# A fused patch/text embedding, bidirectional Mamba and mixture-of-experts block: the residual goes through TensorE and ScalarE, the first norm's scaling goes to ScalarE

## The chip, the cores and the metric

The kernel runs on one core of one Trainium2 chip. The metric is the device time of one execution in microseconds. The engines are TensorE (PE in the rows; PEld is its weight load), VectorE (DVE), ScalarE (ACT), GpSimd (POOL) and SyncE (SP, which only issues DMAs here). They run side by side, each through its own list of instructions in order, and wait for each other through semaphores.

## What is computed

64 samples of 48 tokens, each token of 192 features: 16 image patches that are normed and projected, and 32 text tokens that are embedded. Two residual steps follow. What matters here is the first:

```python
h = concatenate([tok(x), txt(...)], axis=1)           # 64 x 48 x 192
x1 = layernorm(h)                                      # "the first norm"
xp = x1 @ bm_in_w.T + bm_in_b ; x_f, x_b = split(xp)
mo = (mamba(x_f) + flip(mamba(flip(x_b)))) @ bm_out_w.T + bm_out_b
h  = h + layernorm(mo + x1) * ln_g + ln_b              # mo + x1: "the residual"
h  = h + moe(layernorm(h))                             # 8 experts, 2 per token
```

The norm of a token is `(h - mean) * rstd`. Written as a scale and a shift it is `h * rstd + (-mean * rstd)`.

## The kernel before

**Two phases.** The Mamba phase takes the first 1,368 us of the profiled execution, the experts' phase the rest. The change lies in the Mamba phase alone.

**Chunks, directions, units.** The 64 samples go in 8 chunks of 8 samples, that is of 384 tokens, held as 3 tiles of 128 tokens. The Mamba state has 384 channels (3 tiles of 128) times 16 state values; a *unit* is one channel tile with four state values, so each direction has 12 units and each chunk 24, numbered 0 to 23 (0 to 11 forward, 12 to 23 backward). For each unit GpSimd multiplies the input into a ring buffer (L646), ScalarE writes the decay factors as exponentials into one of two PSUM tiles (the *decay* step, L630 and L633, once for each half of the unit), VectorE runs the recurrence in PSUM (the scan, L657) and multiplies the result by C into the ring (L659), again in two halves, and TensorE sums the ring with an identity matmul into `py` (the *sum* step, L669, with L672 at each fourth unit). The decay of half i of unit w+1 waits until the multiply of half i of unit w is over, since both use the same PSUM tile.

**The order.** All other work of a chunk is put by hand between the units. The function `plan` makes one list of steps for all engines: *slot* w holds unit w and after it what the tables FRONT, DIR, BACK, KEEP and FETCH put there. Every engine walks the same list and carries out the steps that it has a function for. In slot w ScalarE first does the decay of unit w+1, then the evacuation `y_out` if one is due, then the steps of the slot in the order DIR, BACK, KEEP, FETCH, FRONT. VectorE does the scans of unit w and then its own steps of the slot. FRONT works on the next chunk (c+1), BACK on the one before (c-1); DIR does the projections and the step sizes of a direction. A wait by one engine for a step that stands later in another engine's list therefore stops all that stands behind it.

**The steps around the change**, with the slots of a chunk in which they stand:

- `x1` (slot 9, FRONT): VectorE (`dve_x1`, L436) writes the normed tokens of the next chunk into `x1_new`, three instructions of 128x192, one a token tile. It follows VectorE's `steps` (L588, L592, L594). In slot 10 TensorE transposes `x1_new` (`pe_xT`, L444). In slot 8 of the next chunk ScalarE copies it to `x1` (`act_keep`, L305), which is what the residual reads.
- `out01` (slot 2, BACK): TensorE projects token tiles 0 and 1 of the previous chunk into the PSUM tile `pq` (`pe_out`, L704), and adds the bias row with a one-row matmul (L705). `out2` (slot 4) does tile 2, once `pq` has been read.
- `out01_add` (slot 3) and `out2_add` (slot 5): VectorE adds `x1` to `pq` into `h2` (`dve_out`, L715). Right behind the second it takes the statistics of `h2` (`dve_stat`, L720 and L725).
- In slot 4 ScalarE's `y_out` (L682) for the first channel tile waits for the end of `out2`, since it writes over what `out2` reads, and TensorE's sum of unit 4 waits for that `y_out`.
- In slot 5 ScalarE does `dt01_out` (DIR): two evacuations of TensorE's `dt01` (L562), an absolute value (L567) and an exponential (L569).

Chunks 2 to 5 are the body of a loop on every engine; 0, 1, 6 and 7 are written out. BACK stands in chunks 1 to 7 and, for the last chunk, in an epilogue behind the units; FRONT stands in chunks 0 to 6, and its steps for chunk 0 in a prologue.

Of the kernel before, what the change touches and what calls it, by code (L numbers as in the profile page):

```python
# [72 lines left out]
def build_mamba(nc, a, dram, ident, logits, sem):  # L73

    with ExitStack() as ctx:
        def sb(name, shape, dt=F32):

            return ctx.enter_context(nc.sbuf_tensor(name, shape, dt))
# [47 lines left out]
        hst = sb("hst", [128, NT, 6])  # L126
        hmv = sb("hmv", [128, NT, 2])
        hrs = sb("hrs", [128, 2, NT])
        h_new = sb("h_new", [128, NT, D])
        x1_new = sb("x1_new", [128, NT, D])  # L130
        xT = sb("xT", [KH + 1, 2, CB, L])
# [66 lines left out]
        hb_next_ok = sem("h_taken")  # L198
        hb_ok = sem("h_kept")
        x1_ok = sem("x1_kept")  # L200
        full = [sem(f"front{i}_filled") for i in range(2)]
        free = [sem(f"front{i}_freed") for i in range(2)]
        qfull = sem("back_filled")
# [86 lines left out]
        def pool_keep(gp, c):  # L290

            gp.wait_ge(fv.sem, fv.after("x1", c))
            wait(gp, hb_ok, c)
            gp.tensor_tensor(hb_next[:], h_new[:], ln_b[:].unsqueeze(1).to_broadcast([128, NT, D]), ALU.add).then_inc(hb_next_ok, 1)

# [4 lines left out]
            gp.tensor_copy(hb[:], hb_next[:]).then_inc(hb_ok, 1)  # L300

        def act_keep(act, c):
            act.wait_ge(fv.sem, fv.after("x1", c))
            wait(act, qfree, QJ * (c - 1) + 2)
            act.activation(x1[:], x1_new[:], ACT.Copy).then_inc(x1_ok, 1)  # L305

# [81 lines left out]
        def dve_embed(v, c):  # L388
# [3 lines left out]
            v.scalar_tensor_tensor(img_t[:], proj_sum[:], pneg[:], pq[:, 0:D], ALU.mult, ALU.add).then_inc(img_sb, 1)  # L392
            v.wait_ge(img_sb, c + 1)
            v.wait_ge(fa.sem, fa.after("rsp", c))
            wait(v, fv.sem, fv.after("x1", c - 1))
            wait(v, hb_next_ok, c)
            v.scalar_tensor_tensor(h_new[:, 0, :], img_t[:], prs[:, 1:2], proj_bias[:], ALU.mult, ALU.add).then_inc(fv.sem, 1)
            v.wait_ge(fa.sem, fa.after("lin", c))
# [30 lines left out]
        def dve_x1(v, c):  # L429
            v.wait_ge(fa.sem, fa.after("rsh", c))  # L430
            v.wait_ge(fv.sem, fv.after("haggr", c))
            wait(v, x1_ok, c)
            if not isinstance(c, int) or c > 0:
                wait(v, full[JOB["xT1"][0]], nfull[JOB["xT1"][0]] * (c - 1) + JOB["xT1"][1] + 1)
            for t in range(NT):
                o = v.tensor_scalar(x1_new[:, t, :], h_new[:, t, :], hmv[:, t, 0:1], hrs[:, 1, t:t + 1], ALU.subtract, ALU.mult)  # L436
            o.then_inc(fv.sem, 1)

        def pe_xT(pe, c):
            pe.wait_ge(fv.sem, fv.after("x1", c))  # L440
            for k in range(2):
                p = job_start(pe, f"xT{k}", c)
                for t in range(NT):
                    mm = pe.transpose(p[0:KH, 128 * t:128 * t + 128], x1_new[:, t, k * KH:(k + 1) * KH], ident[:])  # L444
                mm.then_inc(jsem(f"xT{k}", "full"), 1)
# [251 lines left out]
        def pe_out(pe, c, tiles):  # L697

            pe.wait_ge(gated, NC * (2 * c + 2))
            wait(pe, qfree, QJ * c + tiles[0] // 2)  # L700
            for t in tiles:
                at = D * (t % 2)
                for i in range(2 * NC):
                    pe.matmul(pq[:, at:at + D], yg[:, i // NC, i % NC, 128 * t:128 * t + 128], w2t[:, i % NC, :], start=(i == 0), stop=False)  # L704
                mm = pe.matmul(pq[:, at:at + D], ones[0:1, :], outb[:], start=False, stop=True)  # L705
            mm.then_inc(qfull, 1)

        def dve_out(v, c, tiles):

            if tiles[0] == 0:  # L710
                v.wait_ge(x1_ok, c + 1)
                wait(v, h2_out, 16 * c)
            v.wait_ge(qfull, QJ * c + tiles[0] // 2 + 1)
            n = len(tiles)
            v.tensor_tensor(h2[:, tiles[0]:tiles[0] + n, :], pq[:, 0:n * D].rearrange("p (t k) -> p t k", k=D), x1[:, tiles[0]:tiles[0] + n, :], ALU.add).then_inc(qfree, 1)  # L715

        def dve_stat(v, c):
            v.wait_ge(qfree, QJ * c + 2)
# [393 lines left out]
        def _(act):  # L1112
# [16 lines left out]
                "plus": act_plus,  # L1129
                "decay": act_decay,  # L1130
                "y_out": lambda e, c, k: act_y(e, c, *k),
                "rs": lambda e, c, k: act_rs(e, c),
                "rs3": lambda e, c, k: act_rs3(e, c),
                "x3T0_out": lambda e, c, k: act_x3T(e, c, 0),
# [3 lines left out]
        @block.vector  # L1138
        def _(v):
            dve_setup(v)  # L1140
            program(v, {
                "phase": lambda e, c, k: dve_patch_stats(e, c),
                "turns": lambda e, c, k: whole_turns(e, c) if at_start(c) else None,
                "reduce": lambda e, c, k: dve_reduce(e, c),
                "embed": lambda e, c, k: dve_embed(e, c),
                "x1": lambda e, c, k: dve_x1(e, c),
                "steps": dve_steps,
                "scan": dve_scan,
                "out01_add": lambda e, c, k: dve_out(e, c, (0, 1)),
                "out2_add": lambda e, c, k: (dve_out(e, c, (2,)), dve_stat(e, c)),  # L1150
                "h2_norm": lambda e, c, k: scale_h2(e, c) if at_end(c) else None,
                "h2": lambda e, c, k: gain_h2(e, c) if at_end(c) else None,
                "stat3": lambda e, c, k: dve_stat3(e, c),
                "x3": lambda e, c, k: norm_x3(e, c) if at_end(c) else None,
                "logits": lambda e, c, k: dve_router(e, c),
            })
# [585 lines left out]
```

## Time and profile before

| | us |
|---|---|
| median of 3 runs | 1819.27 |
| lowest and highest | 1818.51, 1820.23 |
| the profiled execution | 1820.93 |
| its span, from the first to the last instruction | 1819.1 |
| busy in the span: TensorE | 1500.2 |
| VectorE | 1354.8 |
| GpSimd | 1084.0 |
| ScalarE | 887.0 |

A row of the order of time reads: start in us, duration, engine, line and operation, tiles written and read, and with xN that N instructions of a line are taken together; in square brackets the idle time of the engine just before, and what ended it. TensorE's fp32 matmuls appear as two records each, so x12 is six matmuls. A row of a group of instructions reads: line, engine, operation, tiles, shape and count, then the sum of busy time and the mean in ns of one, then the idle time before them and what ended it.

### The profile page before, as it was taken

To read this page: it belongs to the slowest core of one execution; us is meant where nothing else is said; L and a number is where in the kernel's file an instruction comes from. 1 tells how busy PE (TensorE), PEld (TensorE's weight loads), DVE (VectorE), ACT (ScalarE), POOL (GpSimd) and SP (SyncE) were. 2 spreads that over 40 slices of the span, in tenths; PEclk is the share of its full clock that TensorE was granted. 3 is DMA by queue.
4 is the path that set the end of the run, shared out by engine and by line. 5 is a ranking of instruction groups with operands and counts; after the bars stand their busy time and mean duration, and the time that the engine had idled before them with its cause. 6 is when DMAs were issued, how large, how long until landed. Compare 5 with 4: busy or idle time off the path is not lost. (4 is left out here: it accounts for less than half of the span.)

```text
span 1819.1 us, 20878 instructions
## 1 busy us (share of the span) xinstructions
PE 1500.2 (82%) x5318; PEld 890.1 (49%) x5319; DVE 1354.8 (74%) x1620; ACT 887.0 (49%) x1960; POOL 1084.0 (60%) x638
## 2 busy tenths in 40 slices
PE   5867887789688888968888896898562999999997
PEld 3434454445345444534444453454341666666665
DVE  4299899999989999999999999999967222222222
ACT  2455656566575656566565556665520222222222
POOL 2375776887677678667767776767821233333332
PEclk8788998989889898988998898899885999999999
DMA  3403122240322133032213304123106433333332
GB/s 90 161 21 142 46 103 75 101 147 19 128 71 104 61 111 135 15 145 70 104 53 119 131 19 145 45 105 122 33 13 214 136 86 84 93 84 85 91 86 53
DMA packets 60432, 165.77 MB, mean 91 GB/s; under 512 B 17086, under 2 KB 29100, under 8 KB 60364
## 3 DMA queue, kind: packets, MB, share of 16 engines
q1 hardware_dynamic: 48220, 148.91, 23.9%
q0 software_dynamic: 12144, 16.13, 4.9%
q8 instruction: 21, 0.34, 0.1%
q14 instruction: 47, 0.39, 0.1%
HBM read 152.98 MB, written 12.03 MB: 91 GB/s over the span
## 5 line engine op out<-in xcount | busy, mean ns | idle before, releaser
L646 POOL TENSOR_TENSOR ring<-dtu,brep 128x1536 f32<-128x1536 f32 x192 | 661.1, 3446 | 238.1 <-DVE states L657 194.9
L669 PE MATMUL py<-ring,ident 128*128 128x384 f32 x1536 | 613.8, 548 | 163.9 <-ACT yg L682 112.7
L657 DVE TENSOR_TENSOR_SCAN states<-states,ring 128x768 f32<-128x768 f32 x384 | 673.7, 1754 | 46.3 <-ACT states L633 33.3
L669 PEld LDWEIGHTS py<-ring,ident 128*128 128x128 f32 x1536 | 314.1, 212 | 438.4 <-issue 135.1
L633 ACT ACTIVATE states<-dt_,aneg 128x376 f32<-128x376 f32 x768 | 406.2, 560 | 0.0
L659 DVE TENSOR_TENSOR ring<-states,crep 128x768 f32<-128x768 f32 x384 | 367.6, 957 | 13.2
L630 ACT ACTIVATE states<-zero_cols 128x16 f32<-128x16 f32 x384 | 70.5, 184 | 437.3 <-DVE ring L659 432.1
L1388 DVE COPY yidx<-place 128x1 int32 (+1 forms) x56 | 8.5, 154 | 242.5 <-DMA out_tokens<-ys,yidx 242.4
L1315 POOL DMA_INDIRECT xs<-x_scratch,yidx x56 | 55.6, 992 | 216.7 <-DVE yweight L1394 145.5
L1342 PE MATMUL gu<-w,xsT 128*128 x440 | 154.6, 495 | 5.6 <-issue 5.0
L468 PE MATMUL pf<-xT,wxz 97*128 97x384 f32 (+1 forms) x384 | 146.4, 520 | 9.6 <-ACT zs L483 8.9
L1353 ACT ACTIVATE act_g<-gu 128x768 f32<-128x768 f32 x55 | 44.6, 810 | 190.7 <-PE gu L1347 190.7
L1404 POOL DMA_INDIRECT out_tokens<-ys,yidx x55 | 87.3, 1587 | 75.2 <-issue 42.7
L493 PE MATMUL pf<-xc,tap_diag 128*128 128x384 f32 x384 | 130.6, 488 | 0.0
L1376 PE MATMUL yps<-wd,hidT 128*128 x660 | 116.6, 326 | 1.0 <-ACT hidT L1370 1.0
L641 POOL TENSOR_TENSOR dtu<-dt_,u 128x384 f32<-128x384 f32 x48 | 49.1, 1023 | 113.4 <-DVE dt_ L594 113.4
L1342 PEld LDWEIGHTS gu<-w,xsT 128*128 128x128 f32 x440 | 80.2, 192 | 65.7 <-issue 62.7
L468 PEld LDWEIGHTS pf<-xT,wxz 97*128 97x128 f32 (+1 forms) x384 | 76.1, 204 | 72.0 <-ACT zs L483 17.5
L1376 PEld LDWEIGHTS yps<-wd,hidT 128*128 128x128 f32 x660 | 106.0, 190 | 1.6 <-issue 1.6
L493 PEld LDWEIGHTS pf<-xc,tap_diag 128*128 128x128 f32 x384 | 72.3, 188 | 52.7 <-issue 0.2
L1370 ACT ACTIVATE hidT<-hps 128x768 f32<-128x768 f32 x55 | 44.6, 810 | 103.6 <-PE hps L1364 103.6
L1347 PE MATMUL gu<-rest,xsT 64*128 64x256 f32 (+1 forms) x440 | 85.9, 508 | 0.0
(226 smaller groups left out, 1566.4 us busy)
## 6 DMA issues: line engine op xcount, KB each, us to landing
brep<-b_c_rows SPq DMA_DIRECT2D x64, 768.0 KB, 4.1
crep<-b_c_rows SPq DMA_DIRECT2D x64, 768.0 KB, 5.9
rest<-in_w_rest SPq DMA_DIRECT2D x55, 384.0 KB, 3.2
w<-in_w SPq DMA_DIRECT2D x8, 768.0 KB, 7.5
wd<-in_wd SPq DMA_DIRECT2D x8, 576.0 KB, 7.9
ptok<-in_p_tok SPq DMA_DIRECT2D x8, 384.0 KB, 3.1
pT<-in_p_T SPq DMA_DIRECT2D x8, 384.0 KB, 3.9
out_tokens<-h SPq DMA_DIRECT2D x8, 288.0 KB, 2.2
```

The costliest lines, as they stand in the source:

```text
L468: mm = pe.matmul(p[:, 0:T], wxz[0:rows, d, k, 128 * o:128 * o + 128], xT[0:rows, k].rearrange("p b l -> p (b l)"), start=(k == 0), stop=(k ...
L493: mm = pe.matmul(p[:, 0:T], tap_diag[:, o, k, :], xc[:, o, :, at:at + L], start=(k == 0), stop=(k == KC))
L630: act.activation(start, zero_cols[:].unsqueeze(2), ACT.Copy)
L633: op = act.activation(x0[:, k, :, lo:lo + L - 1], src, ACT.Exp, scale=aneg[:, o, n:n + 1])
L646: gp.tensor_tensor(ring[:, w % NRING], dtu[:, d, o, :].unsqueeze(1).to_broadcast([128, GN, T]), brep[:, ng], ALU.mult).then_inc(dbu_ok, 1)
L657: v.tensor_tensor_scan(h_in, h_in, x_in, 0.0, ALU.mult, ALU.add).then_inc(scan_ok, 1)
L659: v.tensor_tensor(x, h, half_of(crep[:, ng], i), ALU.mult).then_inc(hc_ok, 1)
L669: mm = pe.matmul(py[:, 0:T], ident[:], ring[:, w % NRING, i, :], start=(ng == 0 and i == 0), stop=False)
L1342: pe.matmul(gate_up[i][:, lo:hi], xsT[:, b, 0, :], w13[:, bass.ds(e, 1), HF * i + lo:HF * i + hi].rearrange("p a n -> p (a n)"), start=Tru ...
L1347: mm = pe.matmul(gate_up[i][:, lo:hi], xsT[rows, b, 1, :], rest[rows, b, lo:hi], start=False, stop=True)
L1376: mm = pe.matmul(yps[:, 0:D], hidT[:, b, 128 * k:128 * k + 128], wd[:, bass.ds(e, 1), k, :].rearrange("p a n -> p (a n)"), start=(k == 0), ...
L1404: gp.indirect_dma_start(dram["out"], bass.IndirectOffsetOnAxis(ap=yidx[:, r:r + 1], axis=0), ys[:, b, :], None, compute_op=ALU.add).then_i ...
```

## The change

VectorE's addition of `x1` goes away. TensorE multiplies `x1` by the identity into the same accumulation in `pq`, one more matmul for each token tile, and ScalarE copies `pq` to `h2` (`act_out`); the steps keep their slots. VectorE's step `x1` shrinks to one instruction of 128x3 that makes the shift `-mean * rstd`, and ScalarE writes `x1_new` with three activations that take the scale and the shift per token (`act_x1`). A new semaphore `x1_done` tells that `x1_new` is written. The diff, cut where a line only replaces one semaphore by the other:

```diff
@@ VectorE @@
         def dve_x1(v, c):
             v.wait_ge(fa.sem, fa.after("rsh", c))
             v.wait_ge(fv.sem, fv.after("haggr", c))
-            wait(v, x1_ok, c)
+            wait(v, x1_done, c)
+            v.scalar_tensor_tensor(hshift[:], hmv[:, :, 0], -1.0, hrs[:, 1, :], ALU.mult, ALU.mult).then_inc(fv.sem, 1)
+
+        def act_x1(act, c):
+            act.wait_ge(fv.sem, fv.after("x1", c))
+            wait(act, x1_ok, c)
             if not isinstance(c, int) or c > 0:
-                wait(v, full[JOB["xT1"][0]], nfull[JOB["xT1"][0]] * (c - 1) + JOB["xT1"][1] + 1)
+                wait(act, full[JOB["xT1"][0]], nfull[JOB["xT1"][0]] * (c - 1) + JOB["xT1"][1] + 1)
             for t in range(NT):
-                o = v.tensor_scalar(x1_new[:, t, :], h_new[:, t, :], hmv[:, t, 0:1], hrs[:, 1, t:t + 1], ALU.subtract, ALU.mult)
-            o.then_inc(fv.sem, 1)
+                o = act.activation(x1_new[:, t, :], h_new[:, t, :], ACT.Identity, scale=hrs[:, 1, t:t + 1], bias=hshift[:, t:t + 1])
+            o.then_inc(x1_done, 1)
 
         def pe_xT(pe, c):
-            pe.wait_ge(fv.sem, fv.after("x1", c))
+            pe.wait_ge(x1_done, c + 1)
...
         def pe_out(pe, c, tiles):
 
             pe.wait_ge(gated, NC * (2 * c + 2))
+            pe.wait_ge(x1_ok, c + 1)
             wait(pe, qfree, QJ * c + tiles[0] // 2)
             for t in tiles:
                 at = D * (t % 2)
                 for i in range(2 * NC):
                     pe.matmul(pq[:, at:at + D], yg[:, i // NC, i % NC, 128 * t:128 * t + 128], w2t[:, i % NC, :], start=(i == 0), stop=False)
+                pe.matmul(pq[:, at:at + D], ident[:], x1[:, t, :], start=False, stop=False)
                 mm = pe.matmul(pq[:, at:at + D], ones[0:1, :], outb[:], start=False, stop=True)
             mm.then_inc(qfull, 1)
 
-        def dve_out(v, c, tiles):
+        def act_out(act, c, tiles):
 
             if tiles[0] == 0:
-                v.wait_ge(x1_ok, c + 1)
-                wait(v, h2_out, 16 * c)
-            v.wait_ge(qfull, QJ * c + tiles[0] // 2 + 1)
+                wait(act, h2_out, 16 * c)
+            act.wait_ge(qfull, QJ * c + tiles[0] // 2 + 1)
             n = len(tiles)
-            v.tensor_tensor(h2[:, tiles[0]:tiles[0] + n, :], pq[:, 0:n * D].rearrange("p (t k) -> p t k", k=D), x1[:, tiles[0]:tiles[0] + n, :], ALU.add).then_inc(qfree, 1)
+            act.activation(h2[:, tiles[0]:tiles[0] + n, :].rearrange("p t k -> p (t k)"), pq[:, 0:n * D], ACT.Copy).then_inc(qfree, 1)
 
         def dve_stat(v, c):
             v.wait_ge(qfree, QJ * c + 2)
...
@@ ScalarE's steps @@
                 "y_out": lambda e, c, k: act_y(e, c, *k),
+                "out01_add": lambda e, c, k: act_out(e, c, (0, 1)),
+                "out2_add": lambda e, c, k: act_out(e, c, (2,)),
+                "x1": lambda e, c, k: act_x1(e, c),
@@ VectorE's steps @@
-                "out01_add": lambda e, c, k: dve_out(e, c, (0, 1)),
-                "out2_add": lambda e, c, k: (dve_out(e, c, (2,)), dve_stat(e, c)),
+                "out2_add": lambda e, c, k: dve_stat(e, c),
```

Where the instructions stand is shown at three places of the loop's body. In the rows `h<-pq` is the write of `h2`, `states<-dt_` the decay, `dtu` and `ea` are `dt01_out`, `qst` and `qmv` the statistics; the words behind "waits" are the semaphores.

VectorE at the end of slot 5, before:

```order
L657 SCALAR_TENSOR_TENSOR states<-states,ring 128x768 [waits decay_ready]
L659 TENSOR_TENSOR ring<-states,crep 128x768 [waits scan_done]
L715 TENSOR_TENSOR h<-pq,x 128x192 [waits back_filled]
L720 BN_STATS qst<-h 128x6 [waits back_freed]
L720 BN_STATS qst<-h 128x6 x2
L725 BN_AGGR qmv<-qst 128x2 [waits back_dve]
```

VectorE at the same place, now:

```order
L665 SCALAR_TENSOR_TENSOR states<-states,ring 128x768 [waits decay_ready]
L667 TENSOR_TENSOR ring<-states,crep 128x768 [waits scan_done]
L729 BN_STATS qst<-h 128x6 [waits back_freed]
L729 BN_STATS qst<-h 128x6 x2
L734 BN_AGGR qmv<-qst 128x2 [waits back_dve]
```

The addition is gone, and `back_freed`, which the statistics wait for, is now raised by ScalarE.

ScalarE in slot 5, from the decay of unit 6 to that of unit 7, before:

```order
L630 ACTIVATE states<-zero_cols 128x16 [waits hc_ready]
L633 ACTIVATE states<-dt_,aneg 128x8x47 x2
L562 ACTIVATE dtu<-pf,dtb 128x384 [waits front0_filled,dir_act,dbu_ready]
L562 ACTIVATE dtu<-pf,dtb 128x384 [waits front1_filled]
L567 ACTIVATE ea<-dtu 128x768 [waits front1_freed,front0_freed]
L569 ACTIVATE ea<-ea 128x768 [waits dir_act]
L630 ACTIVATE states<-zero_cols 128x16 [waits hc_ready,dir_dve]
```

ScalarE in slot 5, now:

```order
L638 ACTIVATE states<-zero_cols 128x16 [waits hc_ready]
L641 ACTIVATE states<-dt_,aneg 128x8x47 x2
L570 ACTIVATE dtu<-pf,dtb 128x384 [waits front0_filled,dir_act,dbu_ready]
L570 ACTIVATE dtu<-pf,dtb 128x384 [waits front1_filled]
L575 ACTIVATE ea<-dtu 128x768 [waits front1_freed,front0_freed]
L577 ACTIVATE ea<-ea 128x768 [waits dir_act]
L724 ACTIVATE h<-pq 128x192 [waits back_filled]
L638 ACTIVATE states<-zero_cols 128x16 [waits hc_ready,dir_dve]
```

The copy stands behind all of `dt01_out`, in front of the decay of unit 7.

VectorE in slot 9, before:

```order
L594 TENSOR_TENSOR dt_<-dt_,ea 128x1152 [waits dir_dve]
L436 TENSOR_SCALAR x_new<-h_new,hmv,hrs 128x192 [waits x1_kept,front1_filled,front_dve,front_act]
L436 TENSOR_SCALAR x_new<-h_new,hmv,hrs 128x192 x2
L657 SCALAR_TENSOR_TENSOR states<-states,ring 128x768 [waits decay_ready,c_spread2,dbu_ready]
L659 TENSOR_TENSOR ring<-states,crep 128x768 [waits scan_done]
```

ScalarE in slot 9, now:

```order
L641 ACTIVATE states<-dt_,aneg 128x8x47 x2
L491 ACTIVATE zs<-pf 128x384 [waits front1_filled,y_gated]
L491 ACTIVATE zs<-pf 128x384 [waits front0_filled]
L444 ACTIVATE x_new<-h_new,hshift,hrs 128x192 [waits front1_filled,x1_kept,front_dve]
L444 ACTIVATE x_new<-h_new,hshift,hrs 128x192 x2
L638 ACTIVATE states<-zero_cols 128x16 [waits hc_ready,dir_dve]
```

The three writes of `x1_new` now stand on ScalarE behind its two evacuations of slot 9, in front of the decay of unit 11; on VectorE one instruction of 128x3 has taken their place.

## Rows read from the trace of the kernel before

**Rows 1.** The page: busy time of each engine, share of the span, instructions.

```profile
PE 1500.2 (82%) x5318; PEld 890.1 (49%) x5319; DVE 1354.8 (74%) x1620; ACT 887.0 (49%) x1960; POOL 1084.0 (60%) x638
```

**Rows 2.** Who waited for whom, 200 to 1300 us: total us, times, longest.

```profile
DVE states L657 <- ACT states L633: 27.4, 21, 2.3
...
ACT yg L682 <- PE pq L705: 6.8, 4, 3.3
```

**Rows 3.** Groups of instructions on VectorE, by shape, 0 to 1400 us.

```profile
L436 DVE TENSOR_SCALAR x_new<-h_new,hmv,hrs 128x192 f32<-128x192 f32 x24 | 12.4, 571 | 0.7 <-ACT hrs L427 0.7
L715 DVE TENSOR_TENSOR h<-pq,x 128x384 f32<-128x384 f32 x8 | 4.4, 550 | 11.4 <-PE pq L705 11.4
L715 DVE TENSOR_TENSOR h<-pq,x 128x192 f32<-128x192 f32 x8 | 2.8, 349 | 2.9 <-PE pq L705 2.9
...
L326 DVE TENSOR_SCALAR pneg<-pmv 128x1 f32<-128x1 f32 x8 | 1.2, 154 | 0.3
```

**Rows 4.** VectorE in order of time, end of slot 5 of chunk 4.

```profile
766.86 0.35 DVE L715 TENSOR_TENSOR h<-pq,x 128x192 f32<-128x192 f32 x1
767.24 0.88 DVE L720 BATCH_NORM_STATS2 qst<-h 128x6 f32<-128x192 f32 x3
...
768.61 1.77 DVE L657 TENSOR_TENSOR_SCAN states<-states,ring 128x768 f32<-128x768 f32 x1
```

**Rows 5.** ScalarE in order of time, slots 4 and 5 of chunk 4.

```profile
763.99 0.55 ACT L682 ACTIVATE yg<-py 128x128 f32<-128x128 f32 x2 [1.16 <-PE pq L705]
...
768.40 1.23 ACT L562 ACTIVATE dtu<-pf,dtb 128x384 f32<-128x384 f32 x2 [0.24 <-PE pf L552]
...
771.40 0.19 ACT L630 ACTIVATE states<-zero_cols 128x16 f32<-128x16 f32 x1
```

**Rows 6.** TensorE in order of time, slots 1 to 5 of chunk 4.

```profile
735.74 4.54 PE L669 MATMUL py<-ring,ident 128*128 128x384 f32 x8 [3.69 <-ACT yg L682]
...
761.22 2.22 PE L704 MATMUL pq<-w2t,yg 128*128 128x192 f32 x12
...
764.68 2.84 PE L669 MATMUL py<-ring,ident 128*128 128x384 f32 x8 [0.73 <-ACT yg L682]
```

**Rows 7.** VectorE, ScalarE and TensorE in order of time, slots 4 to 6 of chunk 2.

```profile
444.03 0.35 DVE L715 TENSOR_TENSOR h<-pq,x 128x192 f32<-128x192 f32 x1
...
445.78 1.77 DVE L657 TENSOR_TENSOR_SCAN states<-states,ring 128x768 f32<-128x768 f32 x1
...
445.27 1.03 ACT L562 ACTIVATE dtu<-pf,dtb 128x384 f32<-128x384 f32 x2
...
448.57 0.19 ACT L630 ACTIVATE states<-zero_cols 128x16 f32<-128x16 f32 x1 [0.47 <-DVE ring L659]
...
433.05 1.56 PE L669 MATMUL py<-ring,ident 128*128 128x384 f32 x4 [1.01 <-DVE ring L659]
```

**Rows 8.** ScalarE and VectorE in order of time, slots 5 to 7 of chunk 7.

```profile
1240.11 1.14 ACT L562 ACTIVATE dtu<-pf,dtb 128x384 f32<-128x384 f32 x2 [1.32 <-PE pf L552]
...
1242.97 0.17 ACT L630 ACTIVATE states<-zero_cols 128x16 f32<-128x16 f32 x1
...
1238.02 1.73 DVE L657 TENSOR_TENSOR_SCAN states<-states,ring 128x768 f32<-128x768 f32 x1
...
1244.27 1.76 DVE L657 TENSOR_TENSOR_SCAN states<-states,ring 128x768 f32<-128x768 f32 x1 [0.86 <-ACT states L633]
```

**Rows 9.** VectorE and ScalarE in order of time, slots 9 and 10 of chunk 2.

```profile
476.01 1.63 DVE L436 TENSOR_SCALAR x_new<-h_new,hmv,hrs 128x192 f32<-128x192 f32 x3
...
480.34 0.19 ACT L630 ACTIVATE states<-zero_cols 128x16 f32<-128x16 f32 x1 [6.17 <-DVE ring L659]
```

**Rows 10.** ScalarE's nearest activations, and VectorE in the prologue, in order of time.

```profile
37.12 0.31 ACT L923 ACTIVATE w2t<-py 128x192 f32<-128x192 f32 x1
...
454.67 0.61 ACT L383 ACTIVATE resid<-resid,halfpi 128x382 f32<-128x382 f32 x1
...
43.13 0.96 DVE L436 TENSOR_SCALAR x_new<-h_new,hmv,hrs 128x192 f32<-128x192 f32 x3 [0.68 <-ACT hrs L427]
```

More of the change, by code:

```diff
@@ L128, in build_mamba @@
         hrs = sb("hrs", [128, 2, NT])
+        hshift = sb("hshift", [128, NT])
         h_new = sb("h_new", [128, NT, D])
@@ L200, in build_mamba @@
         x1_ok = sem("x1_kept")
+        x1_done = sem("x1_normed")
         full = [sem(f"front{i}_filled") for i in range(2)]
@@ L292, in pool_keep @@
             gp.wait_ge(fv.sem, fv.after("x1", c))
+            alone(gp)
             wait(gp, hb_ok, c)
@@ L302, in act_keep @@
         def act_keep(act, c):
-            act.wait_ge(fv.sem, fv.after("x1", c))
+            act.wait_ge(x1_done, c + 1)
             wait(act, qfree, QJ * (c - 1) + 2)
@@ L394, in dve_embed @@
             v.wait_ge(fa.sem, fa.after("rsp", c))
-            wait(v, fv.sem, fv.after("x1", c - 1))
+            wait(v, x1_done, c)
             wait(v, hb_next_ok, c)
@@ L431, in dve_x1 @@
             v.wait_ge(fv.sem, fv.after("haggr", c))
-            wait(v, x1_ok, c)
+            wait(v, x1_done, c)
+            v.scalar_tensor_tensor(hshift[:], hmv[:, :, 0], -1.0, hrs[:, 1, :], ALU.mult, ALU.mult).then_inc(fv.sem, 1)
+        def act_x1(act, c):
+            act.wait_ge(fv.sem, fv.after("x1", c))
+            wait(act, x1_ok, c)
             if not isinstance(c, int) or c > 0:
-                wait(v, full[JOB["xT1"][0]], nfull[JOB["xT1"][0]] * (c - 1) + JOB["xT1"][1] + 1)
+                wait(act, full[JOB["xT1"][0]], nfull[JOB["xT1"][0]] * (c - 1) + JOB["xT1"][1] + 1)
             for t in range(NT):
-                o = v.tensor_scalar(x1_new[:, t, :], h_new[:, t, :], hmv[:, t, 0:1], hrs[:, 1, t:t + 1], ALU.subtract, ALU.mult)
-            o.then_inc(fv.sem, 1)
+                o = act.activation(x1_new[:, t, :], h_new[:, t, :], ACT.Identity, scale=hrs[:, 1, t:t + 1], bias=hshift[:, t:t + 1])
+            o.then_inc(x1_done, 1)
         def pe_xT(pe, c):
-            pe.wait_ge(fv.sem, fv.after("x1", c))
+            pe.wait_ge(x1_done, c + 1)
             for k in range(2):
```

## The prediction, made before the changed kernel was run

> **What bounds the kernel now.** The page's busy times come first: TensorE has the most, 1500.2 us, VectorE 1354.8 us [rows 1], but these add up two phases. The order of time on VectorE in the Mamba phase is the view that decides: scan and multiply follow each other with hardly a gap, and the steps of the slots stand between them. What VectorE waits for there is little: 27.4 us in 1,100 us for ScalarE's decay, in 21 places [rows 2]. So VectorE sets the Mamba phase. Whatever it is relieved of shortens the phase, and whatever it is made to wait for lengthens it, unless another engine is in the way. The second view is therefore the order of instructions on ScalarE, since VectorE's statistics in slot 5 now wait for a copy by ScalarE and ScalarE keeps strictly to its list.
>
> **What VectorE is relieved of.** The 24 `x1` instructions take 12.4 us, the two additions 0.55 and 0.35 us a chunk [rows 3]. In the loop three `x1` instructions take 1.63 us [rows 9]. The new one of 128x3 has no row; it lies between nothing and the 0.15 us of a 128x1 instruction plus some more [rows 3], and I take 0.2 us. So step `x1` gives back 1.43 us in each of chunks 0 to 6: 7 x 1.43 = 10.0 us. The additions give back 0.9 us in each of chunks 1 to 7, if nothing takes their place; that is counted below, slot by slot.
>
> **ScalarE's part of x1 costs nothing in the loop.** The three activations wait for VectorE's shift, then take at most 3 x 0.61 us by the nearest row with a pointer operand, which has twice the columns [rows 10]. ScalarE is idle there for 6.17 us, until the first half of unit 10 is through on VectorE [rows 9]. The shift comes when the unit starts, so the activations have the scan and multiply of one half, about 2.7 us, as cover. TensorE's transposes of slot 10 come after that.
>
> **What takes the place of the second addition** is the heart of the forecast. VectorE's statistics can start only when ScalarE has copied tile 2. On ScalarE the copy stands behind the decay of unit 6, whose second half waits for VectorE's last multiply of unit 5, and behind all of `dt01_out`. So VectorE, at the end of unit 5, waits for a decay half, `dt01_out` and the copy. I work it out for three kinds of chunk. The copy of 192 columns out of PSUM is 0.31 us by a row of that shape [rows 10], with 0.05 us for the hand-over: 0.36. From the start of the statistics to the next scan it is 768.61 - 767.24 = 1.37 us [rows 4].
>
> *Chunks 1, 2 and 6* (TensorE on time, rows of chunk 2). VectorE's addition starts at 444.03 and the next scan at 445.78. Without the first addition all that hangs on VectorE comes 0.5 us earlier, so `dt01_out` starts at 445.27 - 0.5 = 444.77 and lasts until ScalarE is free, 448.57 - 0.47 = 448.10, that is 2.83 us [rows 7]. Next scan: 444.77 + 2.83 + 0.36 + 1.37 = 449.33 instead of 445.78, so 3.55 us later. TensorE's two added matmuls of slot 2 vanish in its idle 1.01 us [rows 7].
>
> *Chunks 3, 4 and 5* (TensorE late, rows of chunk 4). After the loop's turn TensorE stands 3.69 us idle, and from there to the wait at 764.68 its rows carry no idle time [rows 6]. ScalarE's `y_out` waits 1.16 us for the end of `out2`, and `dt01_out` waits for TensorE too [rows 5]. Such waits of `y_out` are four in all, 6.8 us, three of 1.16 and the 3.3 of chunk 7 [rows 2]. So TensorE's three added matmuls lie on the path. Six matmuls take about 2.15 of the 2.22 us of their row, one 0.36 [rows 6], three 1.07 us. Next scan: 768.40 + 1.07, plus the 3.00 us from there to 771.40 [rows 5], plus 0.36 + 1.37 = 774.20 instead of 768.61: 5.6 us later.
>
> *Chunk 7.* `dt01_out` waits 1.32 us for TensorE and ends at 1242.97 [rows 8]. Next scan: 1242.97 + 1.07 + 0.36 + 1.37 = 1245.77 instead of 1238.02, 7.75 us; the wait of 0.86 us for a late decay in unit 7 goes away in return, as ScalarE has caught up [rows 8]: 6.9 us.
>
> **Ends of the phase.** In the prologue `x1` is on the path: 0.96 us on VectorE [rows 10] becomes 0.2 us and three activations between 0.31 and 0.61 us each, which is 0.2 to 1.1 us more; I take 0.5. In the epilogue everything is in series; three matmuls more are 1.07 us, and the copies cost about what the additions did: 1.0.
>
> **The sum.** 3 x 3.55 + 3 x 5.6 + 6.9 = 34.3; less 10.0; plus 1.5 = 25.8 us more. The profiled span is 1819.1, its execution 1820.93, 0.1% over the median of 1819.27. 1819.3 + 25.8 gives **1845 us**, 1.4% slower.
>
> **Bounds.** Downwards: TensorE's added 1.07 us is absorbed in all of chunks 3, 4, 5 and 7 (4.3 less), the copy and the hand-over overlap `dt01_out` (1.5 less), the prologue costs least (0.3), `x1` gives back as much as its instructions' sum plus a little (1.4), and the shifted work meets less of the waits on ScalarE's decay (up to 4 of the 27.4 [rows 2]). That is 1833. Upwards: chunks 1, 2 and 6 behave like the loop's (3 x 2.05 = 6), and some microseconds of lateness on TensorE: 1856.
>
> **Rivals.**
>
> *The relief reaches the end.* VectorE's statistics would find the copy ready, for instance if the list let ScalarE copy before `dt01_out`. Then it is 7 x (1.43 + 0.9) = 16.3 less, 1.5 more at the ends: 1804. For it speaks that VectorE is the busy engine and ScalarE half idle [rows 1]; against it the order of ScalarE's instructions, which leaves no freedom. [...] 6%.
>
> *The same stall with a TensorE that falls behind.* While VectorE waits in slot 5, TensorE runs out of sums and stands idle about 3 us. After 3.69 us of idle time eight records took 4.54 us, where 2.84 us is usual [rows 6], 1.7 us more. If that hits slots 6 and 7, the image projection of the next chunk comes late and VectorE's embedding in slot 7 waits for it. It decides if TensorE's lateness exceeds the distance between the two. Price: 1.7 x 6 chunks with that projection, and the 6 us of chunks 1, 2 and 6: 1845 + 16 = 1861. 11%.
>
> *The gain and the stall cancel.* It would need a stall of about 2 us a chunk, that is ScalarE doing `dt01_out` before VectorE ends unit 5, against rows 5 and 7: 1819. 2%.
>
> **Chances.** The forecast and its bounds 81%, the three rivals 6, 11 and 2. The range reaches from 1833 up to near the second rival, 1860, and should hold the time 8 times in 10. A measurement of this kernel can tell about 0.2% from no change. Faster by more 6%, within it 3%, slower by more 91%.
>
> **What the changed profile would show.** VectorE's statistics of `h2` in slot 5 idle for about 4.4 us in chunks 1, 2 and 6, 6.5 in 3 to 5, 8 in chunk 7, put down to ScalarE's copy: some 41 us in all. On ScalarE the copy stands without idle time right behind the exponential of `dt01_out`. VectorE's busy time is about 18 us less. ScalarE's three `x1` activations start right after the 128x3 instruction, and no scan waits after them in slots 10 and 11. `y_out` of slot 4 waits about 1 us longer in chunks 3 to 5 and 7. Wrong would be the forecast if the statistics find no wait, if their wait is under 2 us, or if new waits of VectorE appear in slots 6 to 12.

## The result: 1832.5 us, slower by half of what was forecast

The median of three runs is 1832.52 us (1831.81 to 1833.59) against 1819.27 before: ratio 1.0085, 95% interval 1.006 to 1.0109. The profiled execution took 1833.59 us, its span is 1830.6, that is 11.5 more than before. The direction was right; the time lies just under the low end of the range (1833), and 13.3 us more were measured where the sum said 25.8.

The page of the changed kernel, busy time of each engine, to be read beside [rows 1]:

```profile
PE 1511.6 (83%) x5366; PEld 900.6 (49%) x5367; DVE 1338.6 (73%) x1588; ACT 903.6 (49%) x2000; POOL 1082.8 (59%) x638
```

VectorE is 16.2 us less busy and the kernel is slower, so VectorE waits more. For what, the table of waits says, 200 to 1320 us (total us, times, longest), beside [rows 2]:

```profile
DVE qst L729 <- ACT h L724: 34.0, 7, 7.8
DVE states L665 <- ACT states L641: 25.5, 21, 2.3
...
DVE img_t L395 <- PE pq L315: 3.9, 4, 1.1
...
ACT yg L690 <- PE pq L715: 9.2, 7, 4.3
```

The first line is the new stall: the statistics of `h2` wait for ScalarE's copy, once in each of chunks 1 to 7. Their sum is 34.0 us, where the sum of the prediction had about 41. In order of time, VectorE and then ScalarE, slots 5 and 6 of chunk 4 (compare [rows 4] and [rows 5]):

```profile
763.69 0.96 DVE L667 TENSOR_TENSOR ring<-states,crep 128x768 f32<-128x768 f32 x1
769.04 0.88 DVE L729 BATCH_NORM_STATS2 qst<-h 128x6 f32<-128x192 f32 x3 [4.39 <-ACT h L724]
...
770.40 1.77 DVE L665 TENSOR_TENSOR_SCAN states<-states,ring 128x768 f32<-128x768 f32 x1
```

```profile
764.80 1.06 ACT L641 ACTIVATE states<-dt_,aneg 128x376 f32<-128x376 f32 x2
765.80 1.18 ACT L570 ACTIVATE dtu<-pf,dtb 128x384 f32<-128x384 f32 x2
767.07 0.84 ACT L575 ACTIVATE ea<-dtu 128x768 f32<-128x768 f32 x1
767.94 0.84 ACT L577 ACTIVATE ea<-ea 128x768 f32<-128x768 f32 x1
768.69 0.31 ACT L724 ACTIVATE h<-pq 128x192 f32<-128x192 f32 x1
```

ScalarE works without a gap from the decay through `dt01_out` to the copy, and the copy is last. That is the mechanism of the forecast, to the length of the copy (0.31 us); the statistics start 0.04 us behind its end, where the forecast took 0.05 for the hand-over. But in chunk 4 the forecast had 6.5 us for this wait, and it is 4.39, as in the chunks where TensorE is on time. What differs stands 40 us earlier, where the loop turns. VectorE there, before and then after:

```profile
725.80 0.17 DVE L818 COPY logits<-pq 128x24 f32 x1
728.50 1.76 DVE L657 TENSOR_TENSOR_SCAN states<-states,ring 128x768 f32<-128x768 f32 x1 [2.53 <-POOL ring L646]
```

```profile
726.20 0.17 DVE L827 COPY logits<-pq 128x24 f32 x1
726.29 1.75 DVE L665 TENSOR_TENSOR_SCAN states<-states,ring 128x768 f32<-128x768 f32 x1
```

Before, VectorE stood 2.5 us idle at each of three turns of its loop (568.04, 728.50 and 888.89 us); now it doesn't stand at all. The profile puts the idle time down to GpSimd's ring. And on TensorE, the first sum behind the turn, after, which answers the first row of [rows 6]:

```profile
733.53 2.84 PE L677 MATMUL py<-ring,ident 128*128 128x384 f32 x8 [1.07 <-ACT yg L690]
```

It waits 1.07 us instead of 3.69 and takes 2.84 us instead of 4.54. TensorE is then no longer late in slot 5.

**The account, chunk by chunk.** Marks are the starts of VectorE's patch statistics (`pst`, slot 22), the logits copy at the end of chunk 7 and the one behind the epilogue. The middle column is summed from VectorE's waits between the marks.

| stretch | from what | change, measured | forecast |
|---|---|---|---|
| up to 88 us | prologue | +0.3 | +0.5 |
| chunk 0 | `x1` -1.4; late decays 7.6 -> 5.2 | -3.6 | -1.4 |
| chunk 1 | stall 4.3, relief -2.3, image projection +1.0 | +3.5 | +2.1 |
| chunk 2 | stall 4.4, relief -2.3, late decays 5.6 -> 3.6 | +0.1 | +2.1 |
| chunks 3 to 5 | each: stall 4.4, relief -2.3, idle turn -2.5; image projection twice +1.0 | +0.5 | +12.5 |
| chunks 6 and 7 | stalls 12.1, relief -3.2, late decays +1.5 (a new one of 2.3 in unit 4 of chunk 7, the forecast's 0.86 gone), image projection +0.8, VectorE's 1.7 us wait in [rows 8]'s chunk for `pq` gone | +9.4 | +9.0 |
| epilogue | in series | +0.8 | +1.0 |
| the experts' phase | | +0.5 | 0 |
| sum | | +11.5 | +25.8 |

Twelve of the 14 missing microseconds lie in chunks 3 to 5. The experiments ask what the idle turn was, whether TensorE's lateness came from it, and what each half of the change is worth by itself.

### The profile page after: what moved, and what is told of

Its sections match the earlier page's. It is cut to its first block and busy times, and to the rows that moved or that the text cites. A ratio compares the mean times of both kernels' runs of the same rounds, so it can differ in the third digit from the quotient of the medians.

```text
span 1830.6 us, 20995 instructions
## 1 busy us (share of the span) xinstructions
PE 1511.6 (83%) x5366; PEld 900.6 (49%) x5367; DVE 1338.6 (73%) x1588; ACT 903.6 (49%) x2000; POOL 1082.8 (59%) x638
```

## The experiments

Where the place of VectorE's code is moved, `alone(v)` issues one semaphore increment that nobody waits for; in all these kernels nothing of the computation is left out. Times stand against runs of the kernel before on the same chip.

**x1 alone.** Only `dve_x1`, `act_x1` and what waits for `x1_done` are changed; the residual is added by VectorE as before.

```diff
+            v.scalar_tensor_tensor(hshift[:], hmv[:, :, 0], -1.0, hrs[:, 1, :], ALU.mult, ALU.mult).then_inc(fv.sem, 1)
...
+                o = act.activation(x1_new[:, t, :], h_new[:, t, :], ACT.Identity, scale=hrs[:, 1, t:t + 1], bias=hshift[:, t:t + 1])
```

> Only the first norm goes to ScalarE; VectorE still adds the residual. By the sum of the prediction it is 10.0 us less in the loop and 0.5 more in the prologue: 1809.8 us, if VectorE's idle 2.5 us at each of the three turns of the loop stays. If that idle time is a load of code for VectorE's loop body (before 285 instructions, changed 278, here 282) and this body is short enough, another 7.5 us less: 1802.3, and instruction packets on queue 14 between 560 and 975 us are gone. A rival, that the wait at the turn is for GpSimd's ring as the profile puts it down, expects the turn as before, since nothing of GpSimd's work moved.

Measured: 1809.22 us (1806.17 to 1810.47) against 1819.16, ratio 0.9941 (0.9928 to 0.9953). 10 us less, and the idle turns are still there:

```profile
719.92 1.76 DVE L665 TENSOR_TENSOR_SCAN states<-states,ring 128x768 f32<-128x768 f32 x1 [2.64 <-POOL ring L654]
```

So this half of the change is a gain, of the size of the forecast's term (7 x 1.43 = 10.0).

**The residual alone.** Only `pe_out`, `act_out` and `dve_stat`'s wait are changed.

```diff
+                pe.matmul(pq[:, at:at + D], ident[:], x1[:, t, :], start=False, stop=False)
...
+            act.activation(h2[:, tiles[0]:tiles[0] + n, :].rearrange("p t k -> p (t k)"), pq[:, 0:n * D], ACT.Copy).then_inc(qfree, 1)
```

> Only the residual goes through TensorE and ScalarE; VectorE still writes the first norm. The statistics should wait 4.4 us in chunks 1 to 6 and 7.8 in chunk 7. With the idle time at the loop's turn gone (281 instructions in VectorE's loop body): six times 3.55, plus 6.9, plus 1.0 in the epilogue, less 7.5: 1841 us. With the idle time still there, and TensorE late behind it: 3 x 3.55 + 3 x 5.6 + 6.9 + 1.0 = 35.3 more, 1854.6 us.

Measured: 1853.07 us (1843.94 to 1855.4), ratio 1.0176 (1.0154 to 1.0197), 34 us more. The idle turns stayed. The two halves together make -10 + 34 = +24, which is close to the forecast's 25.8; done together they cost 13. So about 11 us come from neither half, but from something that only the sum of the two removed, and the idle turn, 7.5 us of it, is the candidate. That 34 fits the 35.3 of the expectation is partly luck: in the profiled execution the statistics wait 4.50 us in each of chunks 3 to 5, not 6.5, so TensorE's lateness has no part in it, and its span is 29.1 us longer than that of the kernel before, which is the expectation without that lateness (35.3 - 6.2). The executions lie between 1843.94 and 1855.4; what makes the rest of the median is open.

**What the idle turn hangs on.** Eight increments after the shift's instruction in `dve_x1` make VectorE's loop body as long as before (286 instructions; before 285, after 278). The step stands three times ahead of the loop too, so the body also begins 24 instructions later (447 instead of 423):

```diff
             v.scalar_tensor_tensor(hshift[:], hmv[:, :, 0], -1.0, hrs[:, 1, :], ALU.mult, ALU.mult).then_inc(fv.sem, 1)
+            for _ in range(8):
+                alone(v)
```

> The changed kernel with eight semaphore increments added behind the 128x3 instruction on VectorE, so that its loop body has 286 instructions instead of 278; the work is the same. If the length of VectorE's code decides on the idle 2.5 us at the loop's turn, it is back in all three turns, TensorE comes late behind it, and the statistics of chunks 3 to 5 wait 6.5 us: 1832.5 + 7.5 + 6.2 = 1846 us. If the idle time has to do with GpSimd's ring or with the order of the work, nothing comes back: 1832.5 to 1833.5 us.

Measured: 1832.34 us (ratio 1.0068, 1.0055 to 1.0081), no idle turn. The length of the body alone is not it. The next two kernels move the body without changing it, by increments in VectorE's setup:

```diff
             v.memset(mask[:], 1.0).then_inc(set_dve, 1)
+            for _ in range(60):
+                alone(v)
```

> The kernel before with 60 semaphore increments added in VectorE's setup, far ahead of the loop: the loop's body is the same to the last instruction, 285 of them, only its place in VectorE's code is 60 instructions later. If the idle time at the loop's turn depends on where the body lies against the blocks of 8192 bytes in which queue 14 brings code, it goes away in all three turns, with the loads of queue 14 in the loop and with TensorE's lateness behind it: 1819.2 less 3 x 2.5, 1811.5 us, and some tenths for the setup. If the length of the body decides, or GpSimd's ring: 1819.2.

> The changed kernel with 12 semaphore increments in VectorE's setup; its loop body has 278 instructions as before the edit. From the five kernels seen so far (idle at bodies that begin 426, 431 and 434 instructions into the block of straight code ahead of the loop, not at 423 and 447) a body of this length is clear of a fourth block of code only in a narrow place, and 12 later it is out of it. If the place decides, the 2.5 us come back three times, and TensorE late behind them: 1832.5 + 7.5, 1840 us, up to 1846 with the longer waits of the statistics. If the length decides: 1832.5.

Measured: the kernel before with 60 increments takes 1813.56 us against 1819.37 (ratio 0.9974, 0.9958 to 0.999), without idle turns. The changed kernel with 12 increments takes 1840.63 us (1836.42 to 1846.74; ratio 1.0129, 1.0096 to 1.0161), with the idle turns back. A few instructions that do nothing, ahead of everything, move the medians by 5.8 and 8.1 us.

The first of these is less certain than it looks. The ten executions of the moved kernel lie in two groups, 1810.2 to 1811.8 us with a mean granted clock of 0.913 to 0.914 and 1815.3 to 1818.5 with 0.909 to 0.911, and those of the kernel before on that chip too: 1813.2 to 1813.8 at 0.914 (3 of 13) and 1818.9 to 1820.8 at 0.908 to 0.911. At like clock the moved body is worth only some 3 us, not 7.5. The traces say where the rest stays: the 7.5 us of idle turns are gone, but chunks 3 to 5 together are only 3.4 us shorter, since VectorE's waits for the decay have grown, 558 to 1040 us, the kernel before and then with 60 increments:

```profile
DVE states L657 <- ACT states L633: 10.8, 9, 2.2
```

```profile
DVE states L657 <- ACT states L633: 15.0, 9, 2.2
```

What these waits hang on is told under *Less waiting for the decay* in the next section. The page's list of DMA queues shows what goes with it (packets, MB, share), of the kernel before and then of the changed kernel:

```profile
q14 instruction: 47, 0.39, 0.1%
```

```profile
q14 instruction: 32, 0.26, 0.0%
```

The changed kernel with 12 increments has 47 packets again, the kernel before with 60 has 33. From 570 to 970 us, in the loop, the kernel before has

```profile
q14 instruction: 12, 0.10, 0.1%
```

and the changed kernel has no line for queue 14 at all. So with the idle turn go loads of code, as the page's name for the queue says, and only VectorE's code was moved. All 47 packets have 8,192 bytes in the trace (0.39 MB in all). Packets of 16,384 bytes are there as well, 21 on queue 8, but these are 21 with the idle turn and without it. How many instructions go with a packet can be read in the loop of the kernel before: the last two packets ahead of the next turn start when VectorE has begun 868 and 996 instructions of its part of the trace (its sequencer's among them), in the next two bodies 1153 and 1281, 1438 and 1566. That is 128 apart each time, and 125 to 131 in the other kernels with idle turns. That made a sharper theory: what counts is in how many blocks of 128 instructions the loop's body lies, three or four. My estimate from the starts and lengths of the bodies run so far: with one edge behind 445 to 447 instructions and the others 128 apart, the bodies with idle turns (behind 426, 431, 434 and 435) lie in four blocks, those without (423, 447, 486 and 494) in three. The body of the kernel before, which starts behind 434 instructions, should then lose its idle turn between 10 and 14 increments, and have it again at 10 + 128. By the same count a body of 278 lies in three blocks at 107 places of 128, not only in a narrow one, as the expectation for 12 increments has it; 423 is at most two places ahead of the last of these.

> The kernel before with 10 semaphore increments more in VectorE's setup; nothing of the computation is left out. Theory (place of VectorE's loop body against blocks of 128 instructions decides): the body of 285 instructions starts behind 434 + 10; from the runs so far the offset is narrowed to one or two instructions, by which it still touches four blocks, so the idle time of about 2.5 us at each of the three turns stays, 47 packets on queue 14, time about 1819. Rival (any shift of the setup moves the transfers in time and so removes the idle time): no idle time, about 1813.5.

> The kernel before with 14 increments instead of 10. Theory of the place: the start of the body goes over a block's edge, it touches three blocks, no idle time at the turns, 32 or 33 packets on queue 14, time about 1813. Rival (a load merely delayed, dependent on length or time): as with 10, idle time of 2.5 us three times, 1819.

> The kernel before with 10 + 128 increments. Theory of the place with a period of 128 instructions: the same as with 10, idle time of about 2.5 us at each turn, 47 packets or one or two more on queue 14, about 1819 to 1821. Rival (a period of another size, or only the distance from the start of the program): no idle time, as with 60 increments, about 1813.5 to 1815.

Measured: 1827.85, 1815.7 and 1830.32 us, one execution each. With 10, with 14 and with 138 increments, VectorE at the second turn:

```profile
732.16 1.77 DVE L657 TENSOR_TENSOR_SCAN states<-states,ring 128x768 f32<-128x768 f32 x1 [5.82 <-issue]
```

```profile
723.98 0.17 DVE L818 COPY logits<-pq 128x24 f32 x1
724.06 1.75 DVE L657 TENSOR_TENSOR_SCAN states<-states,ring 128x768 f32<-128x768 f32 x1
```

```profile
732.92 1.76 DVE L657 TENSOR_TENSOR_SCAN states<-states,ring 128x768 f32<-128x768 f32 x1 [5.27 <-issue]
```

Packets on queue 14: 47, 32, 48. The edge lies between 10 and 14, and 128 more give the same again. A period of 256 instructions is ruled out: it would have left 138 half a period away from 10, in two blocks where 10 lies in three. In all 14 traces the count holds: idle turns and 11 to 13 packets on queue 14 from 570 to 970 us where the body lies in four blocks (six kernels), neither where it lies in three (eight). What no theory had: at 10 and 138 the idle turn is not 2.5 but 5.2 to 6.1 us (three together 16.9), and the profile then calls it issue. By the estimate above the body starts there, behind 444 and 572 instructions, one to three instructions ahead of an edge. Packets on queue 14 while VectorE stands idle at the second turn, in the kernel before (725.97 to 728.50 us) and then with 10 increments (726.34 to 732.16 us):

```profile
q14 instruction: 1, 0.01, 1.3%
```

```profile
q14 instruction: 2, 0.02, 0.7%
```

It is one packet in each of the three idle turns of the kernel before and two in each of the six with 10 and 138 increments, the second 3.1 to 3.7 us behind the first. So the longer stop goes with two loads in a row, the shorter with one.

**Does TensorE's lateness come from the idle turn?** VectorE, TensorE, in chunk 4 of the changed kernel with 12 increments:

```profile
772.65 0.88 DVE L729 BATCH_NORM_STATS2 qst<-h 128x6 f32<-128x192 f32 x3 [6.07 <-ACT h L724]
```

```profile
735.84 4.44 PE L677 MATMUL py<-ring,ident 128*128 128x384 f32 x8 [3.55 <-ACT yg L690]
```

The stall is 6.07 us there, as forecast, and 6.08 in chunk 5, but 4.50 in chunk 3, where the turn is idle too. And in the kernel with the residual alone it is 4.50 in all three, with idle turns of 2.4 to 2.6 us. In chunk 4 of that one the first sum behind the turn reads:

```profile
746.45 2.84 PE L669 MATMUL py<-ring,ident 128*128 128x384 f32 x8 [3.74 <-ACT yg L682]
```

So two things are needed: the idle 3.6 us, and that the eight records behind it take 4.4 to 4.5 us instead of 2.84. At the six idle turns of these two kernels they take 2.84 us at the four with a stall of 4.50, and 4.4 at the two with 6.07 and 6.08. The table by stretch tells these apart by TensorE's granted clock (length, busy us and count of PE, PEld, DVE, ACT and POOL, then PEclk); the idle stretch and the one behind it, of the kernel before and of the residual alone:

```profile
732.00:735.70 3.70, 0.05 (x1) 0.00 (x0) 3.63 (x4) 2.22 (x7) 3.35 (x4) 1.00 0.01 2
735.70:740.20 4.50, 4.46 (x9) 2.51 (x10) 4.47 (x4) 2.85 (x8) 4.50 (x2) 0.62 0.00 0
```

```profile
742.70:746.40 3.70, 0.01 (x1) 0.00 (x0) 3.63 (x4) 2.22 (x7) 3.35 (x4) 1.00 0.00 0
746.40:749.20 2.80, 2.75 (x9) 1.70 (x10) 2.77 (x3) 1.93 (x5) 2.80 (x2) 1.00 0.01 3
```

After the same 3.7 us without work the clock was 0.62 on the mean in one case and 1.00 in the other; the trace's record of the clock has only the two levels 0.50 and 1.00, so 0.62 is mostly the lower. Why it differs between the two stays open; where the wait is 1.07 us, as in the changed kernel, the clock stayed at 1.00 here.

**x1 alone, with the body moved.** The kernel of "x1 alone" with 60 increments in VectorE's setup.

> The first norm alone on ScalarE, VectorE still adding the residual, and VectorE's loop body 60 instructions later. If both readings are right this has the gain of the one and of the other: 1809.2 less 7.5, 1801.7 us. If the place of the code has no part in it: 1809.2.

Measured: 1803.69 us (1803.07 to 1805.62), ratio 0.992 (0.990 to 0.994), no idle turn. The gains add, by the medians: 10 for `x1`, 5.5 for the turn (on two chips), of its 7.5. It beats both kernels.

**Where the copy stands.** The forecast's first rival needed ScalarE to copy before `dt01_out`. Here the plan puts the step of slot 5 of BACK ahead of DIR; all else is as in the changed kernel.

```diff
+            if not first:
+                put({5: ["out2_add"]}, 0, c - 1, 0)
...
-                put(BACK, 0, c - 1, 0)
+                put({w: BACK[w] for w in BACK if w != 5}, 0, c - 1, 0)
```

> The changed kernel with ScalarE's copy of token tile 2 in front of dt01_out in slot 5 instead of behind it; nothing else moves. If the wait of the statistics is the work that stands ahead of the copy on ScalarE, the 2.8 us of dt01_out go from it: 1.6 us instead of 4.4 in chunks 1 to 6, about 3 instead of 7.8 in chunk 7: 1832.5 - 16.8 - 4.8 = 1811 us. The rival, that TensorE's added matmuls make the copy late, expects the waits to stay within 1 us of what they were: about 1829.

Measured: 1807.61 us (1805.17 to 1808.8), ratio 0.9938 (0.9917 to 0.996), 25 us less than the changed kernel for one step moved in one list. What is left of the stall is the copy behind the second half of the decay, which itself waits for VectorE's last multiply. ScalarE, then VectorE, in chunk 4:

```profile
754.44 1.06 ACT L641 ACTIVATE states<-dt_,aneg 128x376 f32<-128x376 f32 x2
755.44 0.31 ACT L724 ACTIVATE h<-pq 128x192 f32<-128x192 f32 x1
```

```profile
755.78 0.88 DVE L729 BATCH_NORM_STATS2 qst<-h 128x6 f32<-128x192 f32 x3 [1.49 <-ACT h L724]
```

Six such waits of 1.5 us and one of 3.6 in chunk 7 make 12.5 us.

**The statistics a slot later.** The copy stays behind `dt01_out`; VectorE takes the statistics in slot 6.

```diff
-        BACK = {2: ["out01"], 3: ["out01_add"], 4: ["out2"], 5: ["out2_add"], 6: ["rs"], 7: ["h2_norm"], 11: ["h2"],
+        BACK = {2: ["out01"], 3: ["out01_add"], 4: ["out2"], 5: ["out2_add"], 6: ["stat"], 7: ["rs"], 8: ["h2_norm"], 11: ["h2"],
```

> The changed kernel with VectorE's statistics one slot later (slot 6), and with them ScalarE's reciprocal root (slot 7) and GpSimd's scaling (slot 8). If the wait for the copy is the whole cost, VectorE loses its 34 us of waits: 1798 us. The rival is that the wait moves: ScalarE, which must then find the statistics before its list goes on, delays a decay and VectorE waits about 1.4 us a chunk there: 1808 us.

Measured: 1807.88 us (1806.5 to 1809.04), ratio 0.9934 (0.9922 to 0.9947). In the chunks no statistics wait any more (in the epilogue they wait 16.0 us instead of 14.4), but part of the 34 us comes back as another wait:

```profile
DVE states L665 <- ACT states L641: 33.7, 19, 2.3
```

That is 8.2 us more than in the changed kernel, and the time is the rival's 1808. But only 2.3 us of it have the rival's reason: in unit 6 of chunk 7 ScalarE is late behind `dt01_out` and the copy. The rest stands in units 14 and 19, mostly of chunks 0, 3 and 5, not once a chunk as the rival had it, so its number came out by luck.

**A mixture.** Tiles 0 and 1 of the residual by TensorE and ScalarE, tile 2 by VectorE, on top of the moved `x1` kernel.

```diff
-                pe.matmul(pq[:, at:at + D], ident[:], x1[:, t, :], start=False, stop=False)
+                if t < 2:
+                    pe.matmul(pq[:, at:at + D], ident[:], x1[:, t, :], start=False, stop=False)
...
+                "out2_add": lambda e, c, k: (dve_out(e, c, (2,)), dve_stat(e, c)),
```

> x1 by ScalarE as in the change; of the residual, tiles 0 and 1 go by TensorE and ScalarE's copy (slot 3), tile 2 is added by VectorE as before, so nothing waits behind dt01_out; 60 semaphore increments in VectorE's setup. Against the same with both additions on VectorE (1803.7) VectorE is relieved of 0.55 us in each of 7 chunks. Theory (VectorE sets the phase): 3.5 less, about 0.5 more at the end, 1800.7, no wait for the statistics in slot 5. Rival (earlier multiplies only meet a decay that is not ready, as with the later statistics): 1803 to 1805, with the waits for ScalarE's decay some 3 us more.

Measured: 1805.0 us (1803.22 to 1805.93), ratio 0.9921 (0.9908 to 0.9935), the same as without it within their spreads (two chips). Neither theory has it: the waits for the decay are as before (28.2 us against 28.4), and at the start of the last statistics in the phase's chunks (1064.78 against 1068.64 us) 3.9 us are indeed won. They are lost at the end, where all is in series: from the last logits copy of the chunks to the one behind the epilogue it takes 29.5 us (1319.43 to 1348.97) against 27.2 (1322.63 to 1349.82), and the rest in chunk 7 and in the experts' phase.

## Why the prediction was half right

- *VectorE sets the phase; x1 gives back 10.0.* Right: 10 us less alone. The instruction of 128x3 takes 0.155 us, forecast 0.2. ScalarE's three activations take 1.42 us together in ScalarE's idle time, and the next scans wait for nothing.
- *The stall in slot 5, chunks 1, 2 and 6.* Right: 4.31, 4.39 and 4.31 us (forecast 4.4); chunk 7 7.82 (forecast 8).
- *Chunks 3 to 5.* This is the step that failed: "After the loop's turn TensorE stands 3.69 us idle, and from there to the wait at 764.68 its rows carry no idle time". The rows are right. But I took the idle turn for a fixed part of the kernel, and TensorE's lateness behind it for its consequence. The idle turn goes with a load of VectorE's code (one packet on queue 14 in each 2.5 us, none in the changed kernel) and with where the body lies (it is there behind 434 and 444 instructions, not behind 448), and the change removed 11 instructions ahead of the body (434 to 423) and 7 in it. That took 7.5 us of idle time from VectorE and, with it, TensorE's 3 x 2.05 us: together 13.7 us, about what is missing. Image projections that came late took 2.1 of it back. Even with the idle turn the 2.05 us come only where the clock behind it is low: in two of three chunks of the moved kernel (6.07 and 6.08 us), in none of the residual alone (4.50).
- *The low end of the range.* That 1832.5 lies next to 1833 is luck: the bound was added up from small savings on ScalarE, TensorE and `x1`, and had no term for the turn, the largest thing that went.
- *Less waiting for the decay.* The forecast had up to 4 of it in its bounds and none in its sum; in chunks 0 and 2 it was 2.4 + 2.0. The traces show what the one in unit 19 hangs on. TensorE, ScalarE and VectorE in chunk 2, before and then after:

```profile
522.21 5.48 PE L669 MATMUL py<-ring,ident 128*128 128x384 f32 x8 [3.43 <-ACT yg L682]
528.65 1.17 ACT L562 ACTIVATE dtu<-pf,dtb 128x384 f32<-128x384 f32 x2 [1.72 <-PE pf L552]
532.73 1.77 DVE L657 TENSOR_TENSOR_SCAN states<-states,ring 128x768 f32<-128x768 f32 x1 [1.69 <-ACT states L633]
```

```profile
523.44 4.28 PE L677 MATMUL py<-ring,ident 128*128 128x384 f32 x8 [3.43 <-ACT yg L690]
528.87 1.17 ACT L570 ACTIVATE dtu<-pf,dtb 128x384 f32<-128x384 f32 x2 [0.70 <-PE pf L560]
532.94 1.77 DVE L665 TENSOR_TENSOR_SCAN states<-states,ring 128x768 f32<-128x768 f32 x1 [0.66 <-ACT states L641]
```

The same eight matmul records behind the same 3.43 us of idle time take 5.48 us at a granted clock of 0.50 and 4.28 at 0.65; `dt01` comes that much later, ScalarE's `dt01_out` with it, and then the decay. In chunks 1 to 6 of all 14 traces, 84 cases, the wait in unit 19 follows these records without exception: none where they take 2.84 or 2.85 us (clock 1.00, 21 cases), 0.66 to 0.74 us where they take 4.1 to 4.54 (0.62 to 0.67, 46 cases), 1.66 to 1.82 where they take 5.48 or 5.49 (0.50 or 0.51, 17 cases). It explains why two of three chunks wait longer once the idle turn of the kernel before is gone, and most of what came back when the statistics were moved. The wait in unit 14 goes with the records behind TensorE's idle time in slot 10 in the same way, but more loosely. What sets the clock there stays open: behind 3.43 us without work it was all three, and a shorter idle time in slot 10 (4.80 us instead of 6.33) doesn't decide either, since with `x1` alone it is 4.4 to 4.8 and the clock behind it 0.50 in four of five chunks of 2 to 6.
- *The rival of a TensorE that falls behind.* It came in part: VectorE's embedding in slot 7 waits for the image projection, 3.9 us in four chunks, of 16 that the rival had. TensorE stands idle for 3.24 us during the stall, and the second four records of the sum behind it take 2.93 us in chunks 1, 3, 5 and 6, where the wait comes, and 2.2 to 2.3 in chunks 2 and 4, where it doesn't. VectorE and TensorE in chunk 3, then TensorE in chunk 4:

```profile
621.30 0.41 DVE L395 SCALAR_TENSOR_TENSOR img_t<-proj_sum,pneg,pq 128x192 f32<-128x192 f32 x1 [1.07 <-PE pq L315]
614.96 2.93 PE L677 MATMUL py<-ring,ident 128*128 128x384 f32 x4 [0.82 <-DVE ring L667]
```

```profile
775.88 2.23 PE L677 MATMUL py<-ring,ident 128*128 128x384 f32 x4 [0.34 <-DVE ring L667]
```

- *The signs of being wrong.* One of them was met, "new waits of VectorE appear in slots 6 to 12": these in slot 7. And `y_out` of slot 4 does not wait 1 us longer in chunks 3 to 5: it waits 0.8 us in each of chunks 1 to 6, where it was 1.16 in three of them and nothing in the others, and 4.3 in chunk 7 (3.3 before). So the added matmuls don't vanish in chunk 2's idle 1.01 us as the forecast had it; it cost nothing, as what follows waits for `dt01_out` anyway.

- *The rival of a relief that reaches the end.* Its mechanism is real where the list allows it: 1807.6 us with the copy ahead, 1804 by the rival's sum, with 1.5 us left of six stalls and 3.6 of the seventh. So moving work from the busy VectorE to the half idle ScalarE paid for `x1` (0.9941) and not for the residual (1.0176), with the same two engines: the copy's place in ScalarE's list made the difference.

Compared like for like, the change costs more than its 13.3 us: against the kernel before without idle turns 1832.5 - 1813.6 = 18.9, and with them on both sides 1840.6 - 1819.4 = 21.3. Of the forecast's 25.8 us 6.2 were TensorE's lateness in chunks 3 to 5; without it the sum gives 19.6, near the 18.9. So the measured 13.3 is the price of the change less an accident of placement of some 3 to 8 us. The 18.9 compares medians from different chips, and the group of clock that an execution falls in moves them by 3 us and more.

## What to carry to other kernels

When an operation moves to an idle engine, don't ask how busy that engine is but what stands ahead of the operation in its list, and whether that waits for the engine to be relieved: one step moved in one list was worth 25 us here. When a change adds or removes instructions in a loop or ahead of it, look for idle time at the loop's turn before and after, and for instruction packets in the list of DMA queues (47 with it here, 32 without); here the place of the body alone moved medians by 5.8 and 8.1 us, 0.3% and 0.4%, and single executions by 12.2 us, 0.7%, against 0.85% for the whole change, so it could be judged only with the body moved in both versions. And taking away a stall of the busiest engine can give back less than its length: 3.4 us of 7.5 for the idle turns of the kernel before, 24.6 of 34 when the statistics were moved, as TensorE's clock behind its idle times, and with it the next waits, came out otherwise.

## What was not expected of the hardware

- A loop's turn cost VectorE nothing, 2.4 to 2.65 us or 5.2 to 6.1, by where its body of 278 to 286 instructions lay; 10 and 10 + 128 added instructions gave the same (5.8 and 5.3 us at the second turn), 14 nothing. Four increments of a semaphore more or less thus make 12 us in three turns (1827.9 with 10, 1815.7 with 14, one execution each; 12.2 us in the chunks behind these turns).
- The profile puts it down to something else: to GpSimd's ring at 2.5 us, though moving VectorE's code alone took it away, and to issue at 5.8 us. The packets of 8,192 bytes on queue 14 tell: 47 or 48 with, 32 or 33 without, one in an idle turn of 2.5 us, two in one of 5.2 to 6.1.
- TensorE's granted clock behind 3.7 us without work was 0.62 in one kernel and 1.00 in another; behind 3.43 us it was 0.50, 0.62 to 0.67 or 1.00 in 84 cases, and a wait of VectorE some 10 us later was 1.7, 0.7 or 0 us by it.
